# The first value of an inverse square root, made by one power on GpSimd instead of a square root on ScalarE and a reciprocal on VectorE

**Trace summary.** The page is one execution under the profiler, slowest core; times in us unless marked ns, Lnnn a source line. Parts: engine busy times, 40 slices in busy tenths (PEclk is TensorE's granted clock), DMA queues, the critical chain, the costliest instruction groups (busy, mean ns, idle before and its releaser), DMA issues.

```text
span 751.9 us, 17506 instructions
## 1 busy us (share of the span) xinstructions
PE 712.0 (95%) x6792; PEld 621.1 (83%) x6792; DVE 586.0 (78%) x1077; ACT 554.7 (74%) x724; POOL 608.9 (81%) x782
## 2 busy tenths in 40 slices
PE   1389999999999999999999999999999999999997
PEld 0268888888888888888888888888888888888886
DVE  8896889777977789687887779777896878775544
ACT  4899669966697767966799666976679667676651
POOL 3189998999789996999869997899959996877770
PEclk9999999999999999999999999999999999999999
DMA  8465675977668875878758776688758787755443
GB/s 318 157 170 182 223 270 168 320 246 245 206 232 278 276 226 176 280 239 268 237 185 281 253 236 219 229 280 262 233 184 272 234 281 231 230 163 169 137 142 117
DMA packets 134739, 170.15 MB, mean 226 GB/s; under 512 B 2944, under 2 KB 68736, under 8 KB 134656
## 3 DMA queue, kind: packets, MB, share of 16 engines
q1 hardware_dynamic: 134656, 169.03, 69.8%
HBM read 101.39 MB, written 67.63 MB: 225 GB/s over the span
## 4 chain that ended last, share of the span: by engine, by line
PE 74%; ACT 8%; DVE 6%; POOL 5%; issue 5%; DMA 1%; SPq 0%; ACTq 0%; POOLq 0%; DVEq 0%
PE y_ps L696 37%; PE z_ps L678 35%; ACT u_sb L558 2%; POOL xl L423 2%; ACT zh L573 2%; POOL t_sb L427 1%; DVE t_sb L829 1%; DVE zl L816 1%; ACT osc L521 1%; PE gen_ps L721 1%; POOL ang L370 1%; ACT L521 1%; ACT u_sb L496 1%; DMA W<-v_rows 0%; PE st_ps L656 0%
## 5 line engine op out<-in xcount | busy, mean ns | idle before, releaser
L696 PE MATMUL y_ps<-W,zh 128*128 128x256 f16 x2048 | 345.5, 273 | 5.0 <-DVE t_sb L829 4.6
L678 PE MATMUL z_ps<-W,xh 128*128 128x256 f16 x2048 | 345.9, 274 | 2.6 <-POOL xl L423 2.0
L423 POOL TENSOR_TENSOR xl<-u_sb,xh 128x1024 f16<-128x1024 f32 x128 | 273.7, 2139 | 22.0 <-ACT xh L565 22.0
L678 PE MATMUL z_ps<-W,xl 128*128 128x256 f16 x1024 | 279.4, 273 | 0.0
L816 DVE SCALAR_TENSOR_TENSOR zl<-z_ps,zh 128x512 f16<-128x512 f32 x256 | 164.5, 684 | 147.0 <-ACT zh L573 146.9
L696 PE MATMUL y_ps<-W,zl 128*128 128x256 f16 x1024 | 277.5, 271 | 0.0
L696 PEld LDWEIGHTS y_ps<-W,zh 128*128 128x128 f16 x2048 | 195.1, 96 | 37.0 <-DVE zl L816 5.9
L678 PEld LDWEIGHTS z_ps<-W,xh 128*128 128x128 f16 x2048 | 199.3, 98 | 29.4 <-issue 2.0
L573 ACT ACTIVATE zh<-z_ps 128x1024 f16<-128x1024 f32 x128 | 130.0, 1016 | 125.2 <-PE z_ps L678 125.2
L427 POOL TENSOR_SCALAR t_sb<-x_sb,t_coef 128x512 f32<-128x512 f32 x256 | 200.0, 791 | 0.0
L829 DVE SCALAR_TENSOR_TENSOR t_sb<-y_ps,y_bc,t_sb 128x512 f32<-128x512 f32 x256 | 180.4, 742 | 6.0 <-PE y_ps L696 4.9
(11 more groups left out here) (130 smaller groups left out, 395.2 us busy)
## 6 DMA issues: line engine op xcount, KB each, us to landing
x_sb<-in_x SPq DMA_DIRECT2D x64, 1024.0 KB, 5.5
out<-t_sb SPq DMA_DIRECT2D x63, 1024.0 KB, 5.5
W<-v_rows SPq DMA_DIRECT2D x31, 1032.0 KB, 8.6
out<-t_sb SPq DMA_DIRECT2D x2, 512.0 KB, 2.8
W<-v_rows SPq DMA_DIRECT2D x4, 129.0 KB, 3.1
W<-v_rows SPq DMA_DIRECT2D x1, 516.0 KB, 5.0
v_rows<-v SPq DMA_DIRECT2D x32, 16.0 KB
c_in<-in_coefs SPq DMA_DIRECT2D x1, 256.0 KB, 2.8
```

Of the source, the lines that this page charges most:

```text
L423: pool.tensor_tensor(xl[:, n % 4], u_sb[:, n % 4], xh[:, n % 4], ALU.subtract).then_inc(xl_done, 1)
L678: ins = pe.matmul(z_ps[:, n % 2, i, L * t:L * t + L], u[:, n % 4, 2 * i + s, t, :], W[:, g % 2, row + half, s:s + L], start=n_mm == 0, sto ...
L696: ins = pe.matmul(y_ps[:, i, L * s:L * s + L], z[:, n % 2, 2 * i + t, s, :], W[:, w, row + half, t:t + L], start=n_mm == 0, stop=n_mm == 5)
```

**Old kernel.**

| | before |
|---|---|
| median of 3 runs | 754.17 us (754.1 to 755.21) |
| the profiled execution, its own time | 753.67 us |
| its span in the profile | 751.9 us |
| TensorE (PE) busy | 712.0 us, 95% |
| VectorE (DVE) busy | 586.0 us, 78% |
| ScalarE (ACT) busy | 554.7 us, 74% |
| GpSimd (POOL) busy | 608.9 us, 81% |
| share of TensorE in the chain that ended last | 74% |
| GpSimd idle ahead of the Newton step, 32 times | 78.3 us |

**Task.**

```python
def _gn(v, G=32, eps=1e-5):
    g = v.reshape(B_, G, C_ // G, H_, W_)
    m = jnp.mean(g, axis=(2, 3, 4), keepdims=True)
    s = jnp.var(g, axis=(2, 3, 4), keepdims=True)
    return ((g - m) / jnp.sqrt(s + eps)).reshape(v.shape)

# _L0_conv_ref(u, ...): k1, k2 are bidirectional S4D kernels, one for each axis
    u_f = jnp.fft.rfftn(u, s=(P1, P2), axes=(-2, -1))
    k_f = jnp.einsum('chm,chn->chmn', kf1, kf2)
    y_f = jnp.einsum('bhmn,chmn->bchmn', u_f, k_f)
    y = jnp.fft.irfftn(y_f, s=(P1, P2), axes=(-2, -1))[..., :L1, :L2]
    y = y + jnp.einsum('bhxy,ch->bchxy', u, D)

x = x + _L0_conv_ref(_gn(x), L0_conv_D, ...)
```

**Change tried.** GpSimd raises variance plus eps to the power -0.5 with one `tensor_tensor` on 128 x 2 values, with a constant tile of -0.5 as the second operand, and writes it to `r0`, where the reciprocal stood before. ScalarE's square root and VectorE's reciprocal go, with their places in the orders of these engines; the Newton step on GpSimd stays. One more constant is set at the start, and the counts that wait for the constants are raised by one (not shown).

```diff
-        sd = sb("sd", [P, 2, 2])
+        minus_half = sb("minus_half", [P, 2])
...
+            pool.memset(minus_half[:, :], -0.5).then_inc(s_const, 1)
...
             def newton(gg):
...
+                pool.wait_ge(ve_done, gg + 1)
+                pool.tensor_tensor(r0[:, q, :], ve[:, q, :], minus_half[:, :], ALU.pow).then_inc(rec_done, 1)
                 pool.wait_ge(rec_done, gg + 1)
                 pool.tensor_tensor(nw[:, q, 0:2], r0[:, q, :], r0[:, q, :], ALU.mult).then_inc(nw_done, 1)
...
-            def root(gg):
+            def variance(gg):
                 q = gg % 2
                 ps = 8 * ((gg + 1) % 2)
                 act.wait_ge(stat_ps, dev_count(gg))
                 act.activation(ve[:, q, :], st_ps[:, ps + 4:ps + 6], ACT.Identity, bias=eps_gn[:, 0:1]
                                ).then_inc(ve_done, 1)
-                act.wait_ge(ve_done, gg + 1)
-                act.activation(sd[:, q, :], ve[:, q, :], ACT.Sqrt).then_inc(sd_done, 1)
...
-            def root_reciprocal(gg):
-                dve.wait_ge(sd_done, gg + 1)
-                dve.reciprocal(r0[:, gg % 2, :], sd[:, gg % 2, :]).then_inc(rec_done, 1)
...
             rows_out(0)
-            root_reciprocal(0)
             rows_high(0)
...
             for j in range(PAIRS):
                 sums(j + STAT_LEAD)
-                if j and j % 4 == 0 and j // 4 + 1 < G:
-                    root_reciprocal(j // 4 + 1)
                 tables(j)
                 z_lo(j + 1)
                 results(j)
-                if j == 0:
-                    root_reciprocal(1)
```

More of the change, by code:

```diff
@@ L206, in conv_block @@
         ve_done = sem("ve_done")
-        sd_done = sem("sd_done")
-        rec_done = sem("rec_done")
+        rec_done = sem("inverse_root_ready")
         nw_done = sem("newton_chain")
@@ L353, in _ @@
                       allow_small_or_imprecise_dtypes=True).then_inc(s_const, 1)
-            pool.wait_ge(s_const, 5)
+            pool.wait_ge(s_const, 6)
             pool.affine_select(out=ident[:, :], in_=ident[:, :], compare_op=ALU.not_equal, fill=1.0,
                                base=0, pattern=[[-1, P]], channel_multiplier=1).then_inc(s_const, 1)
-            pool.wait_ge(s_const, 6)
+            pool.wait_ge(s_const, 7)
             pool.tensor_copy(swap[:, 0:N], ident[:, N:P]).then_inc(s_const, 1)
@@ L606, in _ @@
             deviation(0)
-            root(0)
+            variance(0)
             act.wait_ge(s_turn, 1)
@@ L623, in _ @@
                 if j and j % 4 == 0 and j // 4 + 1 < G:
-                    root(j // 4 + 1)
+                    variance(j // 4 + 1)
                 split(j + SPLIT_LEAD)
@@ L627, in _ @@
                 if j == 0:
-                    root(1)
+                    variance(1)
                 if j == 2:
@@ L742, in turn @@
                 return pe.transpose(dst, srcs[:, r, :], ident[:, :])
-            pe.wait_ge(s_const, 8)
+            pe.wait_ge(s_const, 9)
             pe.wait_ge(s_xz, 2)
@@ L977, in _ @@
             dve.wait_ge(s_firsted, 2)
-            dve.wait_ge(s_const, 5)
+            dve.wait_ge(s_const, 6)
             dve.wait_ge(s_dconst, 2)
```

**Predicted.** TensorE was taken to bound the kernel, so other engines' work was worth at most its waits, about 6.6 us. Sum: 754.2 - 3.3 - 1.9 - 0.1 = 748.9 us, range 746.8 to 753.2.

**Effect.** The edit hardly moved the run time (+0.14%).

The changed kernel takes 755.06 us (median of 20 executions, 754.57 to 756.29); the kernel before, on the same chips, 753.90 us (753.62 to 756.61). The ratio is 1.0014, with a 95% interval of 1.0007 to 1.0020: slower by about 0.14%, where 748.9 us (746.8 to 753.2) had been forecast.

The account below looks back on a forecast made before the run.

Parts of the forecast that it names:

- The first group's reciprocal leaves the startup chain: Startup: the reciprocal no longer stands in the chain of waits before the first results; 0.1 us won.
- The single wait of 2.0 us for GpSimd: TensorE's one wait for GpSimd's low half, placed behind the second group's late Newton step; 1.9 us won.
- the waits behind ScalarE: TensorE waits for VectorE where ScalarE is late with the high half of z; 3.3 of 4.6 us won.
- the eight waits: TensorE's waits for VectorE's results after the first 40 us: 4.6 us together, 1.3 us at most.
- six of the sine's loads: ScalarE: of 13 table loads for the sine, six only follow a square root and go with its 14.
- The way to the other side: GpSimd's power takes some 4 us, 0.2 us lost in each of 32 groups: 760 us; chance of slower 0.08.

**Why the prediction was wrong.**

The main cause of the slower time is a meeting of GpSimd and VectorE in the startup: instructions of the two that run side by side slow each other there. The prediction did not look at it. Without the square root's table load and the reciprocal in its way, GpSimd ends the first group's Newton step 2.3 us earlier and goes straight on to three table products. These now run beside VectorE's instructions for the rows of the first `W`: the low rows take 2.45 us instead of 0.88, the diagonal 2.15 instead of 0.28. VectorE's first low half of z comes 3.1 us later, TensorE's second product waits for it and then runs at 1.2 GHz, in 5.1 us instead of 2.6, and the first results come 5.4 us later than in the kernel before. With the power for the first group alone the kernel took 759.38 us beside 754.22 us; with the power for all other groups 751.57 us; and with all 32 powers, but GpSimd held back at the two places where it meets VectorE, 751.56 us beside 753.89. So the meeting costs about 3.5 us of the median (755.06 against 751.56 us; 5.2 us where the first group alone is changed), and the rest of the change wins about 2.3 to 2.6 us.

Point by point:

- **The first group's reciprocal leaves the startup chain and gives 0.1 us.** This is the step that failed. The chain of waits did show the reciprocal there with its 0.15 us, but the step counted what leaves the chain and not what the engine behind it does with the time it gets. In its place the runs showed a loss, 5.2 us with the power for the first group alone.
- **The single wait of 2.0 us for GpSimd stands behind the second group's late Newton step, and 1.9 us of it are won.** Wrong too. That wait ended at 46.97 us, in the kernel before:

```profile
46.97 0.38 PE L678 MATMUL z_ps<-W,xh 128*128 128x256 f16 x2 [1.98 <-POOL xl L423]
```

  It was for the second pair, whose coefficients are those of the first group; the second group's Newton step began only at 55.30 us. The wait vanished in the changed kernel, but TensorE then waited 2.6 us for VectorE's low half of z instead. In the run with both meetings taken away there is again a wait for GpSimd (2.4 us in two waits); that kernel is 1.2 us ahead of the kernel before at pair 3 and 0.4 us behind it at pair 27, so nothing of the term lasted.
- **In the loop 3.3 us are won from the waits behind ScalarE.** The mechanism was right, and the term lacked what the power costs in the loop: 2.6 us are won, about 0.5 us in each of five parts of 16 pairs. Of the eight waits, 4.6 us together, five stood at such places (0.43 to 0.46 us each) and are gone; the longest, 1.27 us at 119 us, became 1.55 us. In the kernel before, each of the five parts has one place where ScalarE runs late with the high half of z. ScalarE, VectorE and TensorE there, in the first of the five:

```profile
204.22 1.28 ACT L535 ACT_TABLE_LOAD   x1
205.51 0.20 ACT L535 ACTIVATE sd<-ve 128x2 f32<-128x2 f32 x1
...
210.04 1.28 ACT L521 ACT_TABLE_LOAD   x1
...
214.89 1.01 ACT L573 ACTIVATE zh<-z_ps 128x1024 f16<-128x1024 f32 x1
```

```profile
215.93 1.29 DVE L816 SCALAR_TENSOR_TENSOR zl<-z_ps,zh 128x512 f16<-128x512 f32 x2 [2.64 <-ACT zh L573]
```

```profile
218.02 0.38 PE L696 MATMUL y_ps<-W,zh 128*128 128x256 f16 x2 [0.43 <-DVE t_sb L829]
```

  The two loads and the root are 2.8 us of ScalarE, VectorE idles 2.6 us for the high half, and of all that TensorE loses 0.43 us. With ScalarE's roots kept, unread, beside the powers, the kernel took 755.16 us instead of 751.57 us (both with the old way for the first group), and the gain was gone. From pair 27 to pair 99 ScalarE's time is worth 3.6 us, close to the 3.3 us of the forecast, and the power takes 1.1 us of them back: in the changed kernel five new waits of about 0.33 us stand 17 us earlier in the parts, and the sum of the waits fell only to 3.7 us. The forecast that six of the sine's loads would go with the root's fourteen was exact.
- **The way to the other side was a power of some 4 us.** It takes 0.745 us on average, 3.8 times a multiplication of the same size, and in the loop the powers cost 1.1 us between pairs 27 and 99, less than ScalarE's time is worth. The kernel became slower because GpSimd came earlier in the first group, not later.

The sum in the traces: 5.2 us lost by pair 27, 2.6 us won back, 2.6 us behind at the end, as the profiled executions differ (756.29 and 753.67 us). The medians differ by 1.2 us; that remainder stays open, as does why the meeting cost 5.2 us with the first group alone and 3.5 us in the changed kernel. The kernels that enter the loop ahead (by 0.8 to 1.2 us at pair 3) are level or 0.5 us behind at pair 27, and the traces show where they lose it: between pairs 8 and 9, at 100 us, GpSimd works without a pause and has the power in its order. With the old way for the first group and the power for the others, that group's coefficients end at 101.10 instead of 100.54 us, ScalarE waits 4.3 us for them instead of 2.8, and TensorE waits 0.66 us for GpSimd's low half, so a lead of 1.0 us becomes a lag of 0.55 us.

**What to carry to other kernels.**

A shorter chain on one engine moves all that this engine does next; before counting the gain, read in the trace what stands behind it in program order and which VectorE instructions run in the stretch into which it moves, above all where GpSimd comes earlier. A wait belongs to the work that it names at that time, so look up when it ended before giving it to a later stage. A change that helps in the loop and harms in the startup can be used in the loop alone: here the old way for one group of 32 turned 755.06 us (beside 753.90 for the kernel before) into 751.57 us (beside 754.22).

**What the runs showed of the hardware.**

- VectorE and GpSimd slow each other in some instructions and not in others. Two VectorE instructions with two tensors in SBUF each took 2.45 us together (0.88 us when GpSimd had only small work), and a `tensor_scalar` from SBUF to SBUF 2.15 us (0.28 us). The latter ran from 37.65 to 39.80 us, and GpSimd's instruction beside it from 37.41 to 39.72 us: VectorE's ended just after GpSimd's. In the loop, too, a `tensor_scalar` of 128 x 256 ended 0.14 to 0.15 us after GpSimd's low half (191.70 after 191.55 us in the kernel before, 197.25 after 197.11 us in the changed one). Four `BATCH_NORM_STATS2`, which read one tensor, took 2.46 us in both kernels, beside GpSimd's table products in the kernel before and beside its residual and low half in the changed one. The Trainium skill, "SBUF — State Buffer", section "Who interferes with whom", says that VectorE and GpSimd share one pair of SBUF ports as an exclusive lock, which VectorE needs for two SBUF inputs and in its two-port modes, and that the one that comes second is blocked for the whole instruction of the other. The numbers here agree with it.
- A power of 128 x 2 values on GpSimd took 714 to 841 ns, a multiplication of that size 196 ns.
- In the changed kernel TensorE did nothing from 52 to 54.5 us, and from 54 to 60 us its granted clock was 0.50: 27 matmuls ran there, where 56 ran at 1.00 in the kernel before. The kernel before has such a stretch as well, 0.50 from 48 to 51 us after its wait of 2.0 us; it costs little there, since the second product needed VectorE's low half, which was ready at 51.27 us.
